# Half chunks of attention spread thinner over tiles, and a combination interleaved with a routing

**Profiler page.** One profiled execution on the slowest core, in us unless ns is written; L12 is line 12 of the kernel. 1 busy time (PEld: TensorE's weight loads), 2 busy tenths in 40 slices (PEclk: granted clock), 3 DMA queues, 4 the chain that ended last, 5 costly groups with the idle time before them and its releaser, 6 DMA issues.

```text
span 398.5 us, 8181 instructions
## 1 busy us (share of the span) xinstructions
PE 312.9 (79%) x2281; PEld 282.5 (71%) x2281; DVE 222.5 (56%) x814; ACT 144.6 (36%) x427; POOL 241.5 (61%) x237
## 2 busy tenths in 40 slices
PE   0832999998956999988851778999887799999960
PEld 0721999998845888876751767887776699898850
DVE  2793386222182488886495738888846922422213
ACT  1240475443422232322560232333226644444420
POOL 1304577777774867684324658787835377777750
PEclk9999999999996899999996699999989989999995
DMA  7614678876682232223116722223234658887715
GB/s 212 123 53 151 201 226 275 227 223 196 189 265 65 64 86 64 86 65 100 51 67 209 227 85 72 86 65 88 69 94 139 209 154 233 275 247 216 212 43 165
DMA packets 44202, 58.52 MB, mean 147 GB/s; under 512 B 6777, under 2 KB 38017, under 8 KB 44161
## 3 DMA queue, kind: packets, MB, share of 16 engines
q1 hardware_dynamic: 37120, 41.75, 35.8%
q0 software_dynamic: 5888, 12.07, 10.1%
q10 hardware_dynamic: 1152, 4.19, 3.1%
HBM read 46.58 MB, written 11.40 MB: 146 GB/s over the span
## 4 chain that ended last, share of the span: by engine, by line
PE 39%; POOL 25%; DVE 12%; issue 9%; DMA 9%; ACT 5%; SPq 0%; ACTq 0%; POOLq 0%; DVEq 0%
PE bank L571 16%; POOL xs L435 10%; PE bank L599 8%; POOL y_scr L443 8%; POOL kv L466 7%; PE bank L631 6%; DMA xs<-rows_scr,row_from 5%; PE bank L518 2%; PE bank L583 2%; ACT rows L741 2%; DVE at_lane L975 2%; DVE xn L872 1%; PE bank L527 1%; DMA gate_sb<-in_L_ffn_gate_w_dram 1%; PE bank L612 1%
## 5 line engine op out<-in xcount | busy, mean ns | idle before, releaser
L571 PE MATMUL bank<-xs_t,w_up 128*128 128x128 f32 x1104 | 151.6, 289 | 8.2 <-DVE hid L1001 3.9
L571 PEld LDWEIGHTS bank<-xs_t,w_up 128*128 128x128 f32 x1104 | 141.2, 203 | 16.3 <-issue 7.0
L443 POOL DMA_INDIRECT y_scr<-y_sb,row_i x92 | 91.4, 994 | 50.4 <-ACT y_sb L767 32.0
L435 POOL DMA_INDIRECT xs<-rows_scr,row_from x92 | 90.2, 980 | 51.6 <-issue 23.9
L1001 DVE TENSOR_TENSOR hid<-silu,bank 128x384 f32<-128x384 f32 x92 | 50.7, 551 | 94.6 <-PE bank L571 92.5
L599 PE MATMUL bank<-w_sb,hid 128*128 x552 | 79.9, 282 | 3.9 <-DVE own L1076 1.8
L599 PEld LDWEIGHTS bank<-w_sb,hid 128*128 128x128 f32 x552 | 70.3, 195 | 6.3 <-issue 5.2
L755 ACT ACTIVATE silu<-bank 128x384 f32<-128x384 f32 x92 | 45.2, 491 | 60.8 <-PE bank L571 58.3
L763 ACT ACTIVATE xs_t<-bank 128x128 f32<-128x128 f32 x92 | 25.4, 276 | 51.7 <-PE bank L583 51.4
L583 PE MATMUL bank<-consts_sb,xs 128*128 128x128 f32 x92 | 27.0, 293 | 19.4 <-DMA xs<-rows_scr,row_from 19.4
L631 PE MATMUL bank<-kv,consts_sb 128*128 128x288 f32 x128 | 38.0, 419 | 5.0 <-POOL kv L466 4.7
(11 more groups left out here) (101 smaller groups left out, 296.2 us busy)
## 6 DMA issues: line engine op xcount, KB each, us to landing
w_up<-in_L_ffn_w_dram SPq DMA_DIRECT2D x184, 176.0 KB
rows_scr<-rows ACTq DMA_DIRECT2D x8, 512.0 KB, 3.3
back<-y_scr SPq DMA_DIRECT2D x16, 256.0 KB, 4.2
xs<-rows_scr,row_from POOLq DMA_INDIRECT x92, 3.3
y_scr<-y_sb,row_i POOLq DMA_INDIRECT x92
x_sb<-in_L_attn_x_dram SPq DMA_DIRECT2D x4, 256.0 KB, 4.4
w_sb<-in_L_ffn_w_dram SPq DMA_DIRECT2D x2, 512.0 KB, 7.1
out_dram<-x_sb SPq DMA_DIRECT2D x8, 128.0 KB, 2.3
```

The costliest lines, as they stand in the source:

```text
L435: g.indirect_dma_start(xs[:, n % RING, :], None, rows_scr[b], bass.IndirectOffsetOnAxis(ap=row_from[:, b, j:j + 1], axis=0)).then_inc(xs_i ...
L443: g.indirect_dma_start(y_scr[b], bass.IndirectOffsetOnAxis(ap=row_i[:, b, j:j + 1], axis=0), y_sb[:, b, j, :], None).then_inc(y_out[b], 16)
L571: ins = pe.matmul(up_bank[:, c * P:(c + 1) * P], w_up[:, n % W_RING, w, c * P:(c + 1) * P], xs_t[:, n % XT_RING, :], start=True, stop=True)
```

**Old kernel.**

- median of 3 runs: 398.29 us (397.52 to 400.23)
- the profiled execution: 400.3 us, span of the core 398.5 us
- TensorE matmul busy: 312.9 us (79%)
- VectorE busy: 222.5 us (56%)
- ScalarE busy: 144.6 us (36%)
- GpSimd busy: 241.5 us (61%)
- key-value product, GpSimd L466: 16 times, 2185 ns each
- rope sum, GpSimd L456: 16 times, 726 ns each
- chain that ended last: PE 39%, POOL 25%, DVE 12%, issue 9%, DMA 9%, ACT 5%

**Task.**

```python
x = x + 0.5 * ffn(layernorm(x))
x = x + attn(layernorm(x))
x = x + 0.5 * ffn(layernorm(x))
# attn: q, k, v = x @ wq, wk, wv; 16 heads of 8; rope on q and k, then relu
kv_cumsum = cumsum(einsum('blhd,blhm->blhdm', K, v), axis=1)
k_cumsum  = cumsum(K, axis=1)
out = (einsum(Q, kv_cumsum) / (einsum(Q, k_cumsum) + 1e-6)) @ wo
# ffn: 8 experts, top 2 of softmax(x @ gate_w.T) + bias, hidden size 352
routed = x[token_idx] * top_scores      # tokens sorted by expert
h = silu(routed @ w1[e]) * (routed @ w3[e]);  y = h @ w2[e]
out = zeros.at[token_idx].add(y)
```

**Modification.** Sequence 0: half chunks 1 to 15 stand beside ten tiles of turn 0, three in two tiles, instead of two in each of eight tiles. The routing steps from `CHOOSE_B` on no longer stand beside tiles but behind turn 0. There the four combinations of sequence 1 are put between `CHOOSE_B`, `CHOOSE_C`, `PLACE_A`, `PLACE_B` and `PLACE_C`, then its first normalisation, `PLACE_D` and `PLACE_E`, the first gathers, and its second normalisation. In turn 1 the first chunk and the first half stand beside tile 0, the other halves beside tiles 1 to 10; the rest stays at tiles 12 to 18.

```diff
-    def attention(b, k, beside, at):
-        for i in at:
-            for part in range(2):
-                if k < STAGES and (part == 0 or k != HALVES) and (part == 1 or k not in ALONE):
-                    beside[i, part] = [lambda k=k: stages(b, k, k + 1)]
-                    k += 1
-        return k
+    def place(steps, beside, slots):
+        slots = iter(slots)
+        for b, k in steps:
+            i, part = next(slots)
+            while (k == HALVES or k in ALONE) and part == 0:
+                i, part = next(slots)
+            beside[i, part] = [lambda b=b, k=k: stages(b, k, k + 1)]
+
+    def both_parts(i0, i1):
+        return [(i, part) for i in range(i0, i1) for part in range(2)]
+
+    def three_in_two(i0, i1):
+        return [(i, part) for i in range(i0, i1) for part in range(2) if part == 1 or i % 2 == 0]
...
-    k = attention(0, COMBINE, beside, range(NT + 1 + BACK, RUN + 1))
+    begin = NT + 1 + BACK
+    place(steps(0, COMBINE, HALVES + 1), beside, both_parts(begin, begin + 4))
+    place(steps(0, HALVES + 1, NORMALISE_2), beside, three_in_two(begin + 4, begin + 14))
+    place(steps(0, NORMALISE_2, ROUTE + CHOOSE_B), beside, both_parts(begin + 14, RUN + 1))
     turns(0, beside)
 
-    begun = COMBINE
-    while k < STAGES:
-        stages(0, k, k + 1)
-        if k == NORMALISE_2B:
-            stages(1, COMBINE, COMBINE + AHEAD)
-            begun = COMBINE + AHEAD
-        k += 1
+    stages(0, ROUTE + CHOOSE_B, ROUTE + CHOOSE_B + 1)
+    for g in range(GROUPS):
+        stages(1, COMBINE + g, COMBINE + g + 1)
+        stages(0, ROUTE + CHOOSE_C + g, ROUTE + CHOOSE_C + g + 1)
+    stages(1, NORMALISE, NORMALISE + 1)
+    stages(0, ROUTE + PLACE_D, STAGES)
     fetch(RUN + LEAD)
+    stages(1, NORMALISE + 1, NORMALISE + 2)
 
     beside = {}
-    attention(1, begun, beside, range(SECOND, NT))
+    place(steps(1, FIRST_CHUNK, HALVES + 1), beside, both_parts(0, 1))
+    place(steps(1, HALVES + 1, NORMALISE_2), beside, three_in_two(1, 12))
+    place(steps(1, NORMALISE_2, STAGES), beside, both_parts(12, NT))
```

More of the change, by code:

```diff
@@ L97 @@
 ALONE = (NORMALISE_2,)
-SECOND = 0
-AHEAD = 1
 BACK = 5
@@ L139, in turns, with steps @@
             fetch(min(r * RUN + i + LEAD + 1, (r + 1) * RUN))
-    def attention(b, k, beside, at):
-        for i in at:
-            for part in range(2):
-                if k < STAGES and (part == 0 or k != HALVES) and (part == 1 or k not in ALONE):
-                    beside[i, part] = [lambda k=k: stages(b, k, k + 1)]
-                    k += 1
-        return k
+    def place(steps, beside, slots):
[9 more added lines that the diff above has]
+        return [(i, part) for i in range(i0, i1) for part in range(2) if part == 1 or i % 2 == 0]
+    def steps(b, k0, k1):
+        return [(b, k) for k in range(k0, k1)]
     for b in range(BATCH):
```

**Estimate beforehand.** No single engine was taken as the limit; the crossing between the tile sequences decides. Its chain put the first up product at 245.8 instead of 220.9; after 7 us given back, net about +13: 411 us, range 402 to 418.

**Outcome.** The kernel now needs 4.6% more time.

| | before | after |
|---|---|---|
| median | 399.26 us (4 runs) | 417.49 us (416.52 to 418.98, 4 runs) |
| ratio to before | | 1.0461, 95% interval 1.0401 to 1.0522 |
| span of the profiled execution | 398.5 us | 417.1 us |
| TensorE matmul busy | 312.9 us | 315.7 us |
| VectorE busy | 222.5 us | 220.9 us |

A forecast was written before the change was run, and what follows sets the result against it.

The forecast's parts named there:

- The mechanism of the crossing: Between the two turns: routing behind the last tile and combinations awaiting y rows delay the first up product, 245.8 instead of 220.9.
- the step that failed: Attention halves, three in two tiles: 1.8 us per tile riding along instead of about 2.4 alone, two to three microseconds won.
- the busy shares that the prediction went by: Attention halves: TensorE nearly full, 18.91 of 20 us, so thinning can only use the remaining twentieth.
- The last product: End of turn 0: with routing steps moved behind the tiles, it comes at about 201.5 us, before 207.9.
- The terms behind it: After turn 0: data back at 210.5, combinations through normalise 14.4, scaling 3, store 4.4, then 7.5 and 6 to 245.8.
- The last step of the sum: Turn 1, from the first up product at 245.8 instead of 220.9 to the kernel's end: net about +13 us.
- the 7 us it names: Turn 1: given back is what combinations and first chunk cost beside tiles 0 to 3, 7 us.
- the 8 by which the halves begin later: Turn 1: the halves begin some 8 us later than before, with four more tiles still to carry.
- The other side: Tail tiles and attention loop latency-bound: thinning saves 5 us a sequence, crossing costs only 6, giving 394 us; faster 0.06.

**Why the direction was right, and why the loss was larger than forecast.**

The forecast was 411 us, a loss of 12 to 13; the measured time is 417.49 us, within the range of 402 to 418 but at its upper end, a loss of 18.2. The mechanism of the crossing was forecast rightly. That the number lands in the range owes something to its width, since one step had the wrong sign and another was put too early.

**Main cause, forecast and shown.** The crossing between the two turns got longer: with the crossing as changed and two half chunks a tile as before the change (dense halves), the kernel took 413.47 us, 3.67% or 14.7 us above the kernel before. Its largest part is the order of the work on VectorE. VectorE works in order, and the change puts the combinations of sequence 1, which wait for y rows, between the routing steps that make the next turn's row list. The row list is then ready at 232.7 in place of 212.2 us, the store of the scaled rows ends at 234.7 in place of 213.4, and the first up product starts at 248.7 in place of 220.9. With all routing steps put ahead of the combinations, and everything else as changed, the kernel took 410.64 us in place of 417.49, 1.0297 of the time before in place of 1.0461. Worked out the other way round, if the parts simply add, it is still more: of the 3.67%, the routing steps put behind the tiles of turn 0 cost 0.74% by themselves (402.33 us), and the combinations, normalisations and first half put ahead of turn 1 cost 0.68% (401.0 us); what is left for the interleaving is 2.25%, 9 us. Its size is thus 7 to 9 of 18 us; the two others are 3 us each, the thinning about 4.

**The thinning: the step that failed.** The change spreads the half chunks of attention from two a tile to three in two tiles. The prediction said that "two to three microseconds are won over both sequences", with 1.8 us for a tile that rides beside the halves. It measured 3.2 us a tile (two more tiles stood before the product behind the last half, which came at 192.35 in place of 185.96), against 1.7 to 2.1 us for a tile with nothing beside it. The thinning lost about 4 us: 417.49 against the 413.47 us with dense halves. The reason was not in the busy shares that the prediction went by. The change alternates the place of the second half chunk, and in two of its tiles in each sequence it stands directly in front of a down product that shares its bank of PSUM, the memory that TensorE writes its products to. TensorE then waits 1.3 us for VectorE's divide. With the halves as thin but never in that place, TensorE's waits on the divide fell from 7.0 to 1.8 us, what they were before the change, and the kernel took 414.04 us, as much as dense. Even then nothing was won in all: from 140 to 180 us, beside halves, TensorE was busy 38.6 of 40 us against 38.0 with dense halves, so that its idle time filled by a small part only, and the last product of turn 0 came 2.5 us later than with dense halves (205.52 against 202.97).

The Trainium skill ("PSUM — Partial Sum Buffer", section "PSUM bank collisions raise a hardware error") asks for semaphores by bank and quadrant (32 partitions) and not by address. The kernel follows it: the down product's columns and the half's sums do not overlap, and yet one waits for the other, 1.34 us in this trace.

**The last product, mis-sized in part for the same reason.** The last product of turn 0 was put at 201.5 and came at 207.35 us. With dense halves it came at 202.97. In the kernel with all routing steps ahead of the combinations, whose turn 0 has the same list of steps as the changed one, it came at 204.87. So the thinning is 1.9 to 4.4 of the 5.9 us of the miss; the profiled execution was slower by 2.5 us for no reason that the list of steps gives, and the other 1.5 were not resolved further.

**The terms behind it.** The y rows came 7.4 us after the last product (214.74) where 9.05 was assumed. From there to the end of the store of the scaled rows 20.0 us were measured where 21.8 were forecast: the store took 2.67 in place of 4.41 us. That the last quarter of scaled rows would stand on ScalarE behind the normalisation's copy was right; it runs at 230.88, right behind that copy. From the store's end to the first up product 13.9 us were measured, 13.5 forecast. The first up product was thus forecast at 245.8 and came at 248.7: of the 5.9 us by which the last product came late, about half is made up by terms that were put too long.

**From the first up product to the end.** The last step of the sum goes from a first up product 24.9 us late to an end 13 us late, and the prediction does not write it out: 24.9 less the 7 us it names would be 17.9. Only if the 7 us are added to the 8 by which the halves begin later, and the two to three us of the thinning taken off, do 12 to 13 come out. Measured, the first up product is 27.8 us late and the end 18.6, so that 9 us were given back where 12 were needed. The halves began 9.9 us later (first key-value sums at 246.40 against 236.52), and 8.7 came behind that; with dense halves 6.5 did (first sums at 242.86, span 411.3 against 398.5). So the 7 us were about right, and the rest is the thinning's, which was put down as a gain.

**The other side.** The strongest way to a faster kernel was that the thinning saves 5 us a sequence. No run showed a saving; the thinning alone took 411.12 us. That run also moved four routing steps out of the tiles, since in turn 0 each tile given to a half chunk is taken from a routing step. With it the thinning seems to cost 2.4% (1.0316, against 1.0074 with dense halves and six routing steps behind the tiles), on top of the whole changed crossing only 0.9% (1.0461 against 1.0367). The profiled executions are nearer to each other, 6.6 us (spans of 409.1 and 402.5) and 5.8 us (417.1 and 411.3). Two differences are seen: with the thinning alone three tiles and not two of sequence 1 have a second half in front of a down product, and the store of the scaled rows took 5.67 us, against 3.08 with the routing steps alone moved. The rest stays open.

**What to carry to other kernels.**

When work of an engine that runs in order is interleaved, look at what each piece waits for: a piece that waits for a late transfer delays every piece behind it, so the chain that others wait for goes first and the waiting pieces last (here that alone was worth 7 us). Work beside a loop is free only in the places where the loop has a stall to fill; before spreading it thinner, check which neighbours each piece gets, above all whether one of them needs the same PSUM bank. And a step moved off a tile makes that tile faster by itself, so count both the tile's gain and the step's new place.

**What the runs showed of the hardware.**

TensorE's clock followed the crossing. After the last product of turn 0 at 207.35 us TensorE was nearly idle, and the granted clock was 0.59 from 210 to 220, 0.50 from 220 to 240 and 0.54 from 240 to 250 us, that is 1.2 GHz for most of it; from 250 to 260 us it was 1.00, 2.4 GHz. The first four matmul records of key-value sums took 2.29 us there, against 1.24 in the kernel before beside its tiles. The Trainium skill ("TensorE: Matmul & The Clock Gate", section "Part 1: The HAM clock gate") says that the throttled clock is the default and that activity releases it. At the crossing the trace agrees: the clock fell once TensorE was idle, and rose again once it worked (6.44 of the ten microseconds from 240 on). The start of the trace does not bear out the first half: from 0 to 5 us TensorE did nothing, and the granted clock of that row is 1.00.

The store of scaled rows (512 KB) and the first gather took other times in each order of steps. For the gather, the chain of the kernel before has

```profile
215.52 4.55 DMA xs<-rows_scr,row_from
```

The first gather was longer where the core moved more while it was under way: 4.55 us at 328 GB/s before, 3.39 at 238 after the change, 3.52 at 230 with the routing steps alone moved behind turn 0. The store took 2.67 us at 196 GB/s after the change, which is its own 512 KB alone. With its own bytes taken off, the others were 35 GB/s before (4.41 us), 88 with the routing steps alone moved (3.08 us) and 168 with the thinning alone (5.67 us). So it was shortest alone and longest beside most, but the two between are in the other order; what sets the two times was only looked at here and not tested.
